# Second attention: the router steps of chunk 2 moved one to three heads earlier, and its scatters issued ahead of chunk 3's reciprocal root

### Which function is being tuned?

```python
def _L1_attn_ref(x, w_qkv, w_out, b_out, proj):      # blocks of 32 tokens
    qp = elu(einsum('bhcsd,hdf->bhcsf', q, proj)) + 1.0
    kp = elu(einsum('bhcsd,hdf->bhcsf', k, proj)) + 1.0
    kv = einsum('bhcsf,bhcsd->bhcfd', kp, v)
    num = einsum('bhcsf,bhcfd->bhcsd', qp, kv)
    z = 1.0 / (einsum('bhcsf,bhcf->bhcs', qp, kp.sum(axis=3)) + 1e-08)
    return (num * z[..., None]).reshape(b, n, d) @ w_out.T + b_out

def _L1_ffn_ref(x, router_w, router_b, w1, b1, w2, b2):
    gates = softmax(x_flat @ router_w + router_b)
    _, topk_idx = top_k(gates, 2)
    expert_mask = one_hot(topk_idx, E).sum(1)
    pos = cumsum(expert_mask, axis=0) - 1             # over all tokens
    expert_mask = expert_mask * (pos < capacity)
    ...
    buf = zeros((E, capacity + 1, D)).at[e_idx, pos_c].add(dispatched)
    h = gelu(einsum('ecd,edh->ech', buf, w1) + b1)
    out = einsum('ech,ehd->ecd', h, w2) + b2
    y = einsum('ned,ne->nd', gathered, gates * valid)

x = x + ga * _L1_attn_ref(layernorm(x) * (1 + ca) + sa, ...)
x = x + gb * _L1_ffn_ref(layernorm(x) * (1 + cb) + sb, ...)
```

### What does the change do?

Only steps 3 and 4 of the loop are written anew. For chunk 2 the turn goes from head 6 of step 3 to head 4, the logits and their shift from head 7 to head 5, the exponentials and the first choice from heads 0 and 1 of step 4 to head 6 of step 3, the second choice from head 3 of step 4 to head 7 of step 3, and positions and slots from head 5 of step 4 to head 0. To make room, chunk 1's second choice goes from head 3 of step 3 to head 2, its positions and slots from head 5 to head 3, and chunk 2's normalising from head 4 to head 3. In GpSimd's queue the scatters of chunk 2 stand ahead of the root of chunk 3. Chunk 3's own steps keep their places.

```diff
+        LATE = CH - 1
+        turn_at = [6] * (CH - 1) + [4, 4]
+        route_at = [7] * (CH - 1) + [5, 7]
+        pos_at = [5] * (CH - 1) + [3, 0, 5]
...
             for t in range(CH):
+                if t == LATE:
+                    dispatch(t - 1)
                 rstd_of(4 * CH + t)
-                if t >= 1:
+                if 1 <= t < LATE:
                     dispatch(t - 1)
             dispatch(CH - 1)
...
+            def exp_gates(t):
+                act.wait_ge(r_shift, t + 1)
+                at = slice(CT * t, CT * (t + 1))
+                act.activation(gates[:, at, :], lg[:, at, :], ACT.Exp).then_inc(r_exped, 1)
...
-                if h == (6 if t < CH else 4) and 1 <= t <= CH:
+                if 1 <= t <= CH and h == turn_at[t]:
                     modulate2(1, t - 1, 0)
-                if h == 0 and t >= 2:
-                    act.wait_ge(r_shift, t - 1)
-                    at = slice(CT * (t - 2), CT * (t - 1))
-                    act.activation(gates[:, at, :], lg[:, at, :], ACT.Exp).then_inc(r_exped, 1)
+                if h == 0 and t >= 2 and t - 2 != LATE - 1:
+                    exp_gates(t - 2)
+                if h == 6 and t == LATE:
+                    exp_gates(t - 1)
...
-                if h == 1 and t >= 2:
+                if h == 1 and t >= 2 and t - 2 != LATE - 1:
                     choose_first(t - 2)
+                if h == 6 and t == LATE:
+                    choose_first(t - 1)
+                if h == 2 and t == LATE:
+                    choose_second(t - 2)
                 if h == 2 and 1 <= t <= CH:
                     residual(t - 1)
-                if h == 3 and t >= 2:
+                if h == 3 and t >= 2 and t not in (LATE, CH):
                     choose_second(t - 2)
-                if h == 4 and 1 <= t <= CH:
+                if h == 7 and t == LATE:
+                    choose_second(t - 1)
+                if 1 <= t <= CH and h == (3 if t == LATE else 4):
                     normalise(4 * CH + t - 1, t - 1, x_row(t - 1), nrm_row(t - 1), nrm_ready)
                 if h == 5 and t < CH:
                     divide(t, 0)
-                if h == 5 and t >= 2:
+                if t >= 2 and h == pos_at[t]:
                     slots(t - 2)
-                if h == 7 and 1 <= t <= CH:
+                if 1 <= t <= CH and h == route_at[t]:
                     shift_logits(t - 1)
...
-                if h == 5 and t >= 2:
+                if t >= 2 and h == pos_at[t]:
...
-                if h == (6 if t < CH else 4) and 1 <= t <= CH:
+                if 1 <= t <= CH and h == turn_at[t]:
...
-                if h == 7 and 1 <= t <= CH:
+                if 1 <= t <= CH and h == route_at[t]:
```

### What did one profiled run look like?

One profiled execution on the slowest core, in us unless ns is written; L12 is line 12 of the kernel. 1 busy time (PEld: TensorE's weight loads), 2 busy tenths in 40 slices (PEclk: granted clock), 3 DMA queues, 4 the chain that ended last, 5 costly groups with the idle time before them and its releaser, 6 DMA issues.

```text
span 775.3 us, 17172 instructions
## 1 busy us (share of the span) xinstructions
PE 641.5 (83%) x6872; PEld 300.9 (39%) x6872; DVE 561.4 (72%) x1346; ACT 453.4 (58%) x875; POOL 154.7 (20%) x204
## 2 busy tenths in 40 slices
PE   4578988999998999899999999679768998624990
PEld 2443322333333333333332332426624555513880
DVE  6889899898888888888978652557877688630333
ACT  2512565777777776677778888333267878203430
POOL 7711010101011120010110111300112004452451
PEclk9957999999999999999999999969888999555996
DMA  4556800000600003200000000500000001003006
GB/s 130 148 146 122 203 1 1 3 1 1 121 4 1 2 1 78 47 2 1 1 2 1 2 2 1 232 14 1 0 2 3 3 3 32 19 17 74 25 28 176
DMA packets 32532, 31.99 MB, mean 41 GB/s; under 512 B 5124, under 2 KB 28812, under 8 KB 32196
## 3 DMA queue, kind: packets, MB, share of 16 engines
q1 hardware_dynamic: 29836, 27.77, 14.2%
q0 software_dynamic: 1792, 2.54, 1.1%
q10 hardware_dynamic: 824, 0.59, 0.3%
HBM read 20.64 MB, written 11.12 MB: 41 GB/s over the span
## 4 chain that ended last, share of the span: by engine, by line
PE 55%; DVE 26%; ACT 8%; issue 4%; DMA 2%; SPq 2%; POOL 2%; POOLq 0%; DVEq 0%; ACTq 0%
PE ps L1361 52%; DVE tmax L1051 11%; DVE KS L1187 3%; ACT pT L806 3%; SPq L469 2%; ACT QS L783 2%; DVE stats L946 2%; DVE nrm L960 1%; POOL slot_in_dram L702 1%; PE ps L1457 1%; ACT KS L885 1%; ACT KS L884 1%; DVE mv L951 1%; DMA KS<-picked_dram 1%; PE ps L1450 1%
## 5 line engine op out<-in xcount | busy, mean ns | idle before, releaser
L1051 DVE TENSOR_REDUCE tmax<-ps 128x1 f32<-128x512 f32 (+3 forms) x640 | 348.3, 602 | 56.2 <-PE ps L1361 52.4
L806 ACT ACTIVATE pT<-ps 128x512 f32<-128x512 f32 (+3 forms) x640 | 289.3, 546 | 120.4 <-PE ps L1361 119.2
L1361 PE MATMUL ps<-KS,QS 64*128 64x512 bf16 (+3 forms) x640 | 158.9, 366 | 31.9 <-DVE tmax L1051 18.0
L1361 PE MATMUL ps<-QS,KS 64*128 64x512 bf16 (+3 forms) x1280 | 164.9, 349 | 1.2 <-ACT pT L806 0.5
L1361 PE MATMUL ps<-pT,Vg 128*32 128x512 f32 (+3 forms) x1280 | 150.5, 543 | 2.2 <-ACT shared L791 1.8
L680 POOL TENSOR_SCALAR_AFFINE_SELECT pT<-pT 128x512 f32<-128x512 f32 x64 | 40.6, 634 | 385.1 <-ACT pT L806 384.9
L1361 PEld LDWEIGHTS ps<-KS,QS 64*128 64x128 bf16 x640 | 48.1, 94 | 171.6 <-DVE tmax L1051 132.1
L1361 PEld LDWEIGHTS ps<-QS,KS 64*128 64x128 bf16 x1280 | 63.6, 95 | 49.2 <-ACT pT L806 19.1
L1361 PE MATMUL ps<-causal,ident 64*128 64x64 bf16 (+1 forms) x512 | 49.7, 213 | 0.0
L610 POOL TENSOR_TENSOR rstd<-ve,neghalf 128x4 f32<-128x4 f32 x20 | 20.4, 1022 | 134.3 <-DVE ve L955 134.3
L1187 DVE SCALAR_TENSOR_TENSOR KS<-ps,KS 128x1024 f32<-128x1024 f32 x32 | 38.9, 1216 | 8.2 <-ACT KS L885 8.2
(11 more groups left out here) (205 smaller groups left out, 668.3 us busy)
## 6 DMA issues: line engine op xcount, KB each, us to landing
QS<-in_L_ffn_w_dram SPq DMA_DIRECT2D x2, 2048.0 KB, 10.4
qk_parts_dram<-shared SPq DMA_DIRECT2D x24, 128.0 KB, 2.6
KS<-qk_parts_dram SPq DMA_DIRECT2D x12, 192.0 KB
picked_dram<-zeros SPq DMA_DIRECT2D x1, 2048.0 KB, 17.9
KS<-picked_dram SPq DMA_DIRECT2D x8, 256.0 KB, 4.3
slot_in_dram<-zeros SPq DMA_DIRECT2D x1, 1320.0 KB, 12.5
QS<-qk_parts_dram SPq DMA_DIRECT2D x20, 64.0 KB
QS<-qk_parts_dram SPq DMA_DIRECT2D x6, 192.0 KB
```

Of the source, the lines that this page charges most:

```text
L806: act.activation(pT[:, u % 3, j, off:CW], ps[:, n % HG, off:CW], ACT.Exp, scale=SCALE)\
L1051: dve.tensor_reduce(tmax[:, it % 2, HG * qi + 2 * pr + o, kc:kc + 1], ps[:, ring_bank(('piece', 2 * a + o)), 0:piece_width(a)], AX.X, ALU. ...
L1361: return pe.matmul(o, lhsT, rhs, start=start, stop=stop, skip_group_check=True)
```

### How long did it take before?

| | |
|---|---|
| median of 3 runs | 779.61 us (777.37 to 779.96) |
| profiled execution | 777.0 us, span 775.3 us |
| PE busy | 641.5 us (83%) |
| DVE busy | 561.4 us (72%) |
| ACT busy | 453.4 us (58%) |
| POOL busy | 154.7 us (20%) |

### What happened to the run time?

Run time went up by 0.57%.

| | before | after |
|---|---|---|
| median | 779.50 us (777.35 to 780.00, 9 runs) | 783.61 us (781.37 to 785.99, 9 runs) |
| profiled execution | 777.0 us, span 775.3 us | 783.61 us, span 781.8 us |

The ratio of after to before is 1.0057, 95% interval 1.0041 to 1.0073: slower by 0.57%.

What follows compares the result with a forecast made beforehand. GpSimd was taken to bound the end of the second attention, as the experts' loads wait for all 32 scatters. Chunk 3's scatters 3.3 us later plus 0.5 us net ahead of the division gave +3.8 us: 783.4 us, range 780.8 to 785.8.

Steps and rivals of the forecast that it cites:

- some 6.2 us late: GpSimd's queue, step 4: chunk 3's root waits for chunk 2's eight scatters until about 683.9, instead of running at 677.41.
- 9.8 were forecast: GpSimd after the last division: chunk 2's scatters start near 673.6 instead of 683.4, taken alone freeing GpSimd by 9.8 us.
- The forecast sum of 3.3 us behind the division: End of second attention: chunk 3's scatters start at 697.0 instead of 693.68, 3.3 us later.
- 2.55 us from the division to the first scatter: Gap seen in step 3 (663.43 to 665.98), carried over to chunk 2's scatters behind step 4's last division.
- 12.54 us: Chunk 3's serial chain from root to slots (677.41 to 689.95), its steps taken as unchanged.
- Half a microsecond net: Ahead of the last division: chunk 2's choices add VectorE work, its logits leave TensorE's way; +0.5 us net, an estimate.
- One was that the last division would come much sooner: Step 4: earlier division and shorter chunk 3 chain, root at about 679.5, time 779 us; no chance of its own given.
- The other reading of the loss: Follow-ups' rival: packing chunk 2's steps into step 3 costs the time, wherever the root stands; 782.5 to 784 us.

Runs made afterwards that it cites:

- the first trace: First profiled execution of the changed kernel, unedited, 783.61 us; set beside the kernel before, profiled at 777.0 us.
- the second: The changed kernel run once more, unedited, for a second trace: 784.1 us (one run); the kernel before, likewise repeated, took 778.61 us.
- the first pair: The first traces of the two unedited kernels: before, profiled at 777.0 us, and after, at 783.61 us.

### Why was the prediction right, and which of its terms was off?

**The main cause: chunk 3's reciprocal root waits behind eight scatters.** It was forecast that the root, standing behind chunk 2's scatters in GpSimd's queue, would start some 6.2 us late. Counted from the last division it started at 12.10 us instead of 6.33, 5.8 us late, at the instant the eighth scatter ended. Shown by putting the root alone back in front: with every router step left in its new place the kernel took 777.16 us against 783.61 with the change, and against 779.35 for the kernel before, measured beside it, a ratio to before of 0.9972 (0.9950 to 0.9993). With four scatters in front the kernel took 778.48 us and with six 780.59.

**Why a head start of 10 us brings nothing.** The scatters of chunk 2 did start 10.1 us sooner (2.19 us behind the last division instead of 12.33; 9.8 were forecast). But the experts' loads wait for the last scatter of chunk 3, and those need slots that come 12.4 us after the root, at the end of a serial chain of normalising, turning, logits, choices and positions. Before, GpSimd was still busy with chunk 2 when they were ready, with 3.7 us to spare. After, the gain turned into a wait of 12.17 us of GpSimd for chunk 3's slots: its first scatter starts 25.34 us behind the last division instead of 22.60, 2.74 us later. With the root in front it starts at 19.48: the moved steps by themselves gain 3.12 us here, and the root behind eight scatters loses 5.86.

The Trainium skill, page "TensorE: Matmul & The Clock Gate", section "Architectural detail: the array is 16× 32×32, not 1× 128×128", calls GpSimd's queue a strict FIFO for each of its cores. The trace agrees: the variances lay ready at 680.58 and the root started only at 686.46, when the scatter ahead of it had ended.

**The forecast sum of 3.3 us behind the division was 2.74.** It took 2.55 us from the division to the first scatter, from a place where positions had to be waited for; behind the last division they were ready and it was 2.19. From the root's start to the slots 12.54 us were carried over and 12.39 measured.

**The term that was mis-sized: the last division itself.** Half a microsecond net was taken for it, an estimate weighing chunk 2's choices on VectorE against its logits leaving TensorE. Measured from chunk 0's first scatter, the division ended 0.94 us later in the first trace and 2.94 us later in the second (31.59 against 28.65); in the three kernels with fewer scatters ahead it was 2.34 to 2.38 us later. The estimate gave the two things that it weighed no sizes of their own, and this is what they measured: chunk 2's logits were shifted, counted from that scatter, 3.84 us sooner than before in the first trace and 1.83 in the second. But from there to the end of the division VectorE now works 5.65 us without a wait instead of 0.87, as chunk 2's two choices (15 instructions, some 3.3 us) stand in that way, with work of the last heads that ran ahead of the logits before. The difference is 4.8 us of delay. How much sooner the logits come goes with TensorE's granted clock in step 3: it was 0.79 in the first trace from chunk 2's root to the last division and 0.60 in the second. No run set that clock by itself. Together with the 2.74 us the two traces give +3.7 and +5.7 us, on either side of the measured +4.1. In the first pair the low estimate for the division and the high one for the part behind it nearly cancelled, by luck, so that the forecast of 783.4 us was closer to the 783.61 us than its terms were.

**The rivals.** One was that the last division would come much sooner once chunk 2's logits no longer held up TensorE, and that chunk 3's chain would shorten. It named a root at about 679.5 us of the trace; the root started at 686.46, the division came later, not sooner, and the chain from the root to the slots lost 0.15 us. The other reading of the loss, that packing the router steps into step 3 costs more than it gives, fell with the root put back in front: packed so, the kernel is 2.2 us faster than before. In its trace the 3.12 us gained behind the last division are mostly taken back by the division, which comes 2.35 us later. What the later division costs by itself was not tried.

### What carries over to other kernels?

When a batch of work is moved ahead in an in-order queue, ask first what stands behind it there and which chain that feeds: here a root of 1.04 us that opens a chain of 12.4 us was put behind 10 us of work that nobody waited for yet. The short instruction that starts the longest remaining chain goes first, and the batch fills the time until the chain's result comes. Work may stand ahead of it only as far as it fits into the wait for its own inputs: here 4.0 us (676.55 to 680.58), room for three scatters of 1.28 us, an estimate, as three were not run; four delayed the root by 0.7 us.

### What was not expected of the hardware?

With the same order of instructions up to that point, TensorE's granted clock in the stretch from chunk 2's root to the last division was 0.79 in one execution after the change, 0.64 in the traces with none and four ahead, 0.65 with six, and 0.60 in the other one after; the stretch took 14.37, 15.79, 15.78, 15.82 and 16.40 us. The clock moved between two levels, 1.2 and 2.4 GHz; in both traces after it fell behind a wait of TensorE for VectorE of 2.4 us, in the first at once (661.28), in the second some 2.4 us later (662.21), behind one more wait of 0.55 us, and only in the first did it come back before the logits. Before the change it fell at 660.32, behind waits of 1.63 and 0.81 us. The Trainium skill, page "TensorE: Matmul & The Clock Gate", section "What's actually happening", names these two levels; the matmul durations agree, 1.13 against 2.08 us for the same four.

An indirect scatter behind another holds GpSimd's queue for 1.28 us from start to start (0.97 us of work and 0.30 of gap), and did so in all traces here, with VectorE busy beside it or idle.
